# A graph network layer chain on one core: the running total of squares in the first layer is added by VectorE instead of GpSimd

## The chip, the core and the metric

The kernel runs on one core of a Trainium2 chip. The core has TensorE (matmul), VectorE, ScalarE, GpSimd and SyncE, each with its own queue of instructions, which wait for each other by semaphores. The metric is the time of one execution on the device in microseconds (us).

## The reference

Four graph layers follow each other on x of 10000 nodes by 512 features with 10000 edges (sorted by dst); each is added to its input and normalized over the features. The change is in the first:

```
msg = relu(x[src] + edge_attr)
agg = segment_sum(msg, dst, num_segments=N)
h = x + agg
h = relu(h @ W1 + b1) @ W2 + b2
h = x + h
mean = h.mean(axis=0); var = h.var(axis=0)
h = (h - mean) * rsqrt(var + 1e-5) * gamma + beta
```

The mean and variance of each feature run over all nodes. They need the sum of h and the sum of h squared over the nodes, which the kernel gathers while it makes h.

## The kernel before, in words

The nodes are cut into 80 tiles of 128 rows, and the tiles into 20 groups of four. A helper, `pipe`, writes out one queue for each engine: a list of entries (step, lag, index), in which the lag says how many groups behind the newest one the entry works. Two rounds of the pattern are unrolled in a hardware loop, with the first four groups and the drain written out. The order in the list is the order in the queue: an instruction that waits holds up all behind it on its engine.

For each group: GpSimd issues gathers by indirect DMA (L784) of the rows of x and of the edge features, after copying six indices (L799). VectorE adds them (addA on mA, L856; addB on mB, L865) and makes onehots. ScalarE makes relu in a rounded type, and VectorE the rest that was rounded off (lowA, L871; lowB, L876), so that TensorE multiplies in two parts. TensorE sums messages into nodes (L1007 to L1010, psA), VectorE adds x (with_x, hs, L884), TensorE transposes (L1019, psT), ScalarE and VectorE split the result (high_h L981, low_h L889, hT). TensorE does the first product (L1030, psG), ScalarE bias and relu (L972) and the rounded part (L976), VectorE the rest (low_g, gT, L894), TensorE the second product (L1040, psU), and VectorE adds x again (residual, ds, L902). This ds goes to memory by SyncE's queue (L768). VectorE adds it to the running total S1 (total, L908), where `real` masks the rows behind the last node. ScalarE squares it (sq, L989), and GpSimd adds the squares to S2 (L820).

There are four slots of sq. ScalarE's square of a tile waits until the addition of the tile four back is done (`s2_in`), and the residual of a tile waits until ScalarE has read the same slot of ds (`sq_in`). At the end of the loop TensorE waits for both totals and sums them over the 128 rows (L1051); from these, small steps on VectorE and GpSimd make the two factors that the next layer applies. In the profile's rows S stands for S1 as well as S2.

Of the kernel before, what the change touches and what calls it, by code (L numbers as in the profile page):

```python
# [25 lines left out]
ALU = mybir.AluOpType  # L26
# [23 lines left out]
def build(nc, x, ea, src_cols, dst_cols, runs, dst_steps, path, path_right, path_left,  # L50
          leaf_dst, leaf_src, dst_rows, w1, b1, w2, bn_cols, wt, b, wc, bc, wl, bl, out):
    ctx = ExitStack()
    with ctx:
        live = []

        def sem(name):
            live.append(nc.alloc_semaphore(name))
            return live[-1]
# [7 lines left out]
        def sb(scope, name, shape, dt=F32):  # L66
            return scope.enter_context(nc.sbuf_tensor(name, shape, dt))
# [55 lines left out]
        with ExitStack() as s:  # L123
# [62 lines left out]
            with nc.Block() as block:  # L186
                @block.sync
                def _(sp):
                    for i, (to, of) in enumerate(((sc, src_cols), (dc, dst_cols), (steps, dst_steps), (pth, path),
                                                  (pr, path_right), (pl, path_left), (ldst, leaf_dst),  # L190
                                                  (lsrc, leaf_src))):
                        sp.dma_start(to[:], of).then_inc(ld[i], 16)

                    sp.wait_ge(ev["rids_in"], 1)
                    sp.dma_start(rid_dram, sg[:, 2, :]).then_inc(ld[8], 16)
                    sp.wait_ge(ld[8], 16)
# [323 lines left out]
        def wait(eng, semaphore, value):  # L520

            if not (isinstance(value, int) and value <= 0):
                eng.wait_ge(semaphore, value)

        def pipe(eng, stages, count, unroll):

            first = 2 * unroll
            for t in range(first):  # L530
                for f, lag, *more in stages:
                    if t - lag >= 0:
                        f(t - lag, (t - lag) % unroll, (t - lag) // unroll, *more)
            with eng.Fori(2, count // unroll) as r:
                for u in range(unroll):
                    for f, lag, *more in stages:
                        f(r * unroll + (u - lag), (u - lag) % unroll, r + (u - lag) // unroll, *more)
            for t in range(count, count + max(stage[1] for stage in stages)):
                for f, lag, *more in stages:
                    if t - lag < count:  # L540
                        f(t - lag, (t - lag) % unroll, (t - lag) // unroll, *more)
# [138 lines left out]
        NQ, Q = NT // 4, 4  # L680
        with ExitStack() as s:
# [20 lines left out]
            sq = sb(s, "sq", [P, Q, D])  # L702
            real = sb(s, "real", [P, NT])
            S1 = sb(s, "S1", [P, D])
            S2 = sb(s, "S2", [P, D])
# [37 lines left out]
            sq_in = sem("l0_sq_in")  # L743
            s2_in = sem("l0_s2_in")
# [8 lines left out]
            with nc.Block() as block:  # L753
# [20 lines left out]
                @block.gpsimd  # L774
                def _(pool):
                    tp.on_gpsimd(pool)
                    pool.memset(gA[:], 0.0).then_inc(clear, 1)
                    pool.memset(gB[:], 0.0).then_inc(clear, 1)
                    pool.memset(S2[:], 0.0).then_inc(clear, 1)
                    pool.wait_ge(clear, 5)  # L780
                    table_mode = pool.value_load(mode_i[0:1, 0:1], min_val=0, max_val=1)

                    def fetch(into, table, field, v, signal, bound):
                        pool.indirect_dma_start(  # L784
                            out=into, out_offset=None, in_=table,
                            in_offset=bass.IndirectOffsetOnAxis(ap=slotidx[:, v, field:field + 1], axis=0),
                            bounds_check=bound, oob_is_err=False).then_inc(signal, 16)

                    def gather(q, v, r, h):
                        k = q * 2 + h  # L790
                        a, b_ = Q * v + 2 * h, 2 * v + h

                        before, round_ = (0, r) if v else (1, r - 1)
                        for w in (gA_ld, mA_ld):
                            for u in (0, 1):
                                wait(pool, w[Q * before + 2 * h + u], 16 * (round_ + 1))
                        wait(pool, gB_ld[2 * before + h], 16 * (round_ + 1))
                        wait(pool, mB_ld[2 * before + h], 16 * (round_ + 1))
                        nc.gpsimd.tensor_copy(slotidx[:, h, :], IDX[:, bass.ds(k, 1), :].rearrange("p a f -> p (a f)")  # L799
                                              ).then_inc(idx_in, 1)  # L800

                        wait(pool, loA, Q * q + 2 * h + 2 - 2 * Q)
                        wait(pool, loB, k + 1 - Q)
                        wait(pool, idx_in, k + 1)
                        pool.nop().then_inc(idx_seen, 1)
                        for u in (0, 1):
                            fetch(gA[:, a + u, :], x, SRC_A + u, h, gA_ld[a + u], N - 1)
                        with pool.If(table_mode > 0):
                            for u in (0, 1):
                                fetch(mA[:, a + u, :], table0, EID_A + u, h, mA_ld[a + u], NP - 1)  # L810
                        with pool.Else():
                            for u in (0, 1):
                                fetch(mA[:, a + u, :], ea, EID_A + u, h, mA_ld[a + u], N - 1)
                        fetch(gB[:, b_, :], x, SRC_B, h, gB_ld[b_], N - 1)
                        fetch(mB[:, b_, :], ea, EID_B, h, mB_ld[b_], N - 1)

                    def squares(q, v, r, u):
                        wait(pool, sq_in, Q * q + u + 1)
                        wait(pool, s2_in, Q * q + u)
                        nc.gpsimd.tensor_tensor(S2[:], S2[:], sq[:, u, :], ALU.add).then_inc(s2_in, 1)  # L820
                    pipe(pool, [(squares, 3, 0), (gather, 0, 0), (squares, 3, 1), (squares, 3, 2), (gather, 0, 1),
                                (squares, 3, 3)], NQ, 2)
                    pool.wait_ge(bn_var, 1)
                    nc.gpsimd.tensor_tensor(col[:, 3, :], col[:, 1, :], power_of[:, 1:2].to_broadcast([P, DC]),
                                            ALU.pow).then_inc(bn_pow, 1)

                @block.vector
                def _(dve):
                    V = nc.vector
# [74 lines left out]
                    def total(q, v, r, u):  # L904
                        t = Q * q + u
                        dve.wait_ge(d_in, t + 1)
                        dve.wait_ge(s1_in, t + 1)
                        V.scalar_tensor_tensor(out=S1[:], in0=ds[:, u, :], scalar=real[:, bass.ds(t, 1)], in1=S1[:],  # L908
                                               op0=ALU.mult, op1=ALU.add).then_inc(s1_in, 1)
                    pipe(dve, [(with_x, 1, 0), (low_g, 2, 0), (addA, 0, 0), (with_x, 1, 1), (lowA, 0, 0),  # L910
                               (low_g, 2, 1), (addB, 0, 0), (addA, 0, 1), (low_g, 2, 2), (lowB, 0, 0),
                               (lowA, 0, 1), (with_x, 1, 2), (low_g, 2, 3), (with_x, 1, 3),
                               (low_h, 1, 0), (addA, 0, 2), (low_h, 1, 1), (residual, 2, 0), (lowA, 0, 2),
                               (total, 2, 0), (addB, 0, 1), (low_h, 1, 2), (residual, 2, 1), (lowB, 0, 1),
                               (total, 2, 1), (addA, 0, 3), (low_h, 1, 3), (residual, 2, 2), (lowA, 0, 3),
                               (total, 2, 2), (residual, 2, 3), (total, 2, 3)], NQ, 2)

                    n = [0]

# [1031 lines left out]
```

## Time and profile before

| | |
|---|---|
| median of 3 runs | 1792.9 us (1791.68 to 1794.59) |
| profiled execution | 1794.13 us, span 1792.3 us |
| mean granted clock of TensorE | 0.938 |
| busy: TensorE, VectorE, GpSimd, ScalarE | 1540.3, 1469.1, 1038.9, 905.2 us |
| GpSimd's adds of squares, L820 | 80, 106.1 us |

The first layer's loop fills about 203 to 786 us of the span. The busy share of an engine is a mean over all stages. Within a stage the idle time of the engine that is busiest, and the name of what ended it, tell what could be gained.

### The profile page before, as it was taken

Reading aid. Unit: us, or ns where it says so; the run is one execution under the profiler, and the core shown is the slowest. Engines: PE = TensorE matmul, PEld = TensorE weight load, DVE = VectorE, ACT = ScalarE, POOL = GpSimd, SP = SyncE. Lnnn points to the kernel's source line nnn. Section 1 sums busy time; section 2 is a strip of 40 time slices with the busy share of each in tenths; the row PEclk is TensorE's granted clock in tenths of the full one; section 3 lists DMA queues with packets and bytes.
Section 4 is the critical chain, followed back from the end, with each engine's and each line's share of the span. In section 5 each row is a group of like instructions: output and inputs, shape, how many; then the busy total and the mean of one; then the engine's idle time right before and its main releaser. Section 6 shows DMA issues by size and latency. Waiting matters only on the chain. (4 is left out here: it accounts for less than half of the span.)

```text
span 1792.3 us, 32895 instructions
## 1 busy us (share of the span) xinstructions
PE 1540.3 (86%) x6701; PEld 1065.5 (59%) x6701; DVE 1469.1 (82%) x3153; ACT 905.2 (51%) x1732; POOL 1038.9 (58%) x1157
## 2 busy tenths in 40 slices
PE   4721699999999999956999997799997999969996
PEld 2311477877777777744877776333334777745443
DVE  8875688888888888629999994699996888848887
ACT  6921344444444444314766665588873333314555
POOL 4614666756666656216655553765632777767662
PEclk9965799999999999977999999899998999979999
DMA  1004354545454543215766664666641211125554
GB/s 43 0 5 141 96 158 128 165 126 157 129 163 130 155 139 122 71 63 184 226 220 222 211 218 138 182 199 193 188 141 40 50 49 50 49 56 161 174 171 161
DMA packets 152320, 236.45 MB, mean 132 GB/s; under 512 B 30371, under 2 KB 61715, under 8 KB 152272
## 3 DMA queue, kind: packets, MB, share of 16 engines
q1 hardware_dynamic: 119568, 169.01, 29.2%
q0 software_dynamic: 32704, 66.92, 13.2%
q8 instruction: 15, 0.25, 0.1%
q14 instruction: 33, 0.27, 0.0%
HBM read 203.24 MB, written 68.20 MB: 151 GB/s over the span
## 5 line engine op out<-in xcount | busy, mean ns | idle before, releaser
L1040 PE MATMUL psU<-w2p,gT 128*128 128x512 f32 x960 | 243.6, 403 | 17.9 <-DVE gT L894 17.4
L1030 PE MATMUL psG<-hT,w1p 128*128 128x512 f32 x960 | 235.4, 398 | 6.0 <-DVE hT L889 6.0
L1313 PE MATMUL n_psU<-wt_parts,n_xT 128*128 128x512 f32 x960 | 235.2, 394 | 0.0
L1040 PEld LDWEIGHTS psU<-w2p,gT 128*128 128x128 f32 x960 | 175.6, 189 | 65.3 <-DVE gT L894 20.9
L1030 PEld LDWEIGHTS psG<-hT,w1p 128*128 128x128 f32 x960 | 181.7, 190 | 50.2 <-issue 5.7
L1313 PEld LDWEIGHTS n_psU<-wt_parts,n_xT 128*128 128x128 f32 x960 | 181.7, 189 | 38.2
L820 POOL TENSOR_TENSOR S<-S,sq 128x512 f32<-128x512 f32 x80 | 106.1, 1327 | 149.7 <-ACT sq L989 146.5
L1193 POOL TENSOR_TENSOR X<-X,aB 128x512 f32 (+1 forms) x80 | 115.6, 1451 | 28.2 <-DMA X<-d_dram 28.0
L1386 POOL DMA_INDIRECT n_gA<-table,n_idx x80 | 87.2, 1090 | 57.8 <-issue 56.8
L784 POOL DMA_INDIRECT gA<-in_x,slotidx x80 | 87.7, 1096 | 48.4 <-POOL slotidx L799 35.0
L989 ACT ACTIVATE sq<-ds,real 128x512 f32<-128x512 f32 x80 | 58.0, 725 | 114.1 <-DVE ds L902 114.1
L894 DVE TENSOR_TENSOR gT<-gf,gT 128x512 fp32r<-128x512 f32 x80 | 91.9, 1148 | 27.1 <-ACT gT L976 27.1
L961 ACT ACTIVATE pA<-mA 128x512 fp32r<-128x512 f32 x80 | 50.3, 629 | 114.3 <-DVE mA L856 110.8
L1530 PE MATMUL n_psA<-n_gA,n_ohA 128*128 128x512 f32 x160 | 87.2, 627 | 21.9 <-DMA n_gB<-table,n_idx 18.3
L1655 ACT ACTIVATE n_xT<-n_psT 128x512 f32<-128x512 f32 x80 | 47.8, 597 | 115.3 <-PE n_psT L1680 115.3
L1609 POOL TENSOR_TENSOR X<-n_xn,cl 128x512 f32 (+1 forms) x80 | 102.5, 1281 | 0.4 <-DVE n_xn L1115 0.4
L1766 POOL DMA_INDIRECT n_gA<-table,n_idx x80 | 80.3, 1004 | 35.5 <-issue 28.1
L784 POOL DMA_INDIRECT mA<-in_ea,slotidx x80 | 82.6, 1033 | 24.4 <-issue 24.4
L1271 ACT ACTIVATE n_xn<-X,n_nb,n_rs 128x512 f32 (+1 forms) x80 | 65.1, 813 | 53.8 <-DVE n_nb L1250 53.8
L1887 PE MATMUL n_psO<-wls,n_aT 128*128 128x512 f32 x160 | 90.5, 650 | 0.0
L1226 DVE TENSOR_TENSOR n_x<-n_x,cB 128x512 f32<-128x512 f32 x80 | 88.4, 1104 | 0.0
L884 DVE TENSOR_TENSOR hs<-psA,xs 128x512 f32<-128x512 f32 x80 | 55.0, 688 | 39.3 <-PE psA L1010 29.7
(330 smaller groups left out, 4030.4 us busy)
## 6 DMA issues: line engine op xcount, KB each, us to landing
xs<-in_x SPq DMA_DIRECT2D x80, 256.0 KB, 4.6
d_dram<-ds SPq DMA_DIRECT2D x80, 256.0 KB, 4.5
X<-d_dram SPq DMA_DIRECT2D x80, 256.0 KB, 3.5
n_x<-in_x SPq DMA_DIRECT2D x80, 256.0 KB, 2.9
table<-n_h SPq DMA_DIRECT2D x80, 256.0 KB, 3.1
n_y<-table SPq DMA_DIRECT2D x80, 256.0 KB
out_x<-n_xo SPq DMA_DIRECT2D x80, 256.0 KB, 2.1
n_rid<-rid_dram SPq DMA_DIRECT2D x80, 64.0 KB, 2.9
```

Source lines behind the costliest of these rows:

```text
L784: pool.indirect_dma_start(out=into, out_offset=None, in_=table, in_offset=bass.IndirectOffsetOnAxis(ap=slotidx[:, v, field:field + 1], axi ...
L820: nc.gpsimd.tensor_tensor(S2[:], S2[:], sq[:, u, :], ALU.add).then_inc(s2_in, 1)
L894: V.tensor_tensor(gT[:, 1, c, :], gf[:, c % 2, :], gT[:, 0, c, :], ALU.subtract).then_inc(gT_lo, 1)
L1030: last_one = mm(psG[m % 2][:, :], w1p[:, i, c, f], hT[:, j, c, :], start=c + i + j == 0, stop=c + i == DC)
L1040: last_one = mm(psU[u % 2][:, :], gT[:, i, c, f], w2p[:, j, c, :], start=c + i + j == 0, stop=c + i == DC)
L1193: nc.gpsimd.tensor_tensor(state(t), state(t), aB[:], ALU.mult).then_inc(da_in, 1)
L1226: V.tensor_tensor(xl[:, u % 2, :], xl[:, u % 2, :], cB[:], ALU.add).then_inc(xc_in, 1)
L1313: last_one = mm(psU[u % 2][:, :], xT[:, u % 2, i, f], wp[:, j, c, :], start=False, stop=c + i == DC)
L1386: pool.indirect_dma_start(out=into, out_offset=None, in_=table, in_offset=bass.IndirectOffsetOnAxis(ap=slotidx[:, c, k, field:field + 1], ...
L1530: mm(psA[u % 4][:, :], ohA[:, u % Q, :], gA[:, u, :], start=True, stop=False)
L1609: nc.gpsimd.tensor_tensor(state(t), xn[:, u % 2, :], cl[:], ALU.add).then_inc(X_in, 1)
L1887: mm(psO[u % 4][:, :], aT[:, u % Q, :], ws[:], start=True, stop=True).then_inc(O_done, 1)
```

## The change

The entries `squares` are taken out of GpSimd's list, which leaves only the gathers. VectorE's list gets four entries `total_of_squares` of the same lag as the residual: one behind addB of the newest group, one behind the fourth addA, and two at the very end of the pattern. The semaphores are the same. TensorE's, ScalarE's and SyncE's lists stay.

```
-                    def squares(q, v, r, u):
-                        wait(pool, sq_in, Q * q + u + 1)
-                        wait(pool, s2_in, Q * q + u)
-                        nc.gpsimd.tensor_tensor(S2[:], S2[:], sq[:, u, :], ALU.add).then_inc(s2_in, 1)
-                    pipe(pool, [(squares, 3, 0), (gather, 0, 0), (squares, 3, 1), (squares, 3, 2), (gather, 0, 1),
-                                (squares, 3, 3)], NQ, 2)
+                    pipe(pool, [(gather, 0, 0), (gather, 0, 1)], NQ, 2)
...
+                    def total_of_squares(q, v, r, u):
+                        t = Q * q + u
+                        dve.wait_ge(sq_in, t + 1)
+                        wait(dve, s2_in, t)
+                        V.tensor_tensor(S2[:], S2[:], sq[:, u, :], ALU.add).then_inc(s2_in, 1)
...
-                               (total, 2, 0), (addB, 0, 1), (low_h, 1, 2), (residual, 2, 1), (lowB, 0, 1),
-                               (total, 2, 1), (addA, 0, 3), (low_h, 1, 3), (residual, 2, 2), (lowA, 0, 3),
-                               (total, 2, 2), (residual, 2, 3), (total, 2, 3)], NQ, 2)
+                               (total, 2, 0), (addB, 0, 1), (total_of_squares, 2, 0), (low_h, 1, 2), (residual, 2, 1),
+                               (lowB, 0, 1), (total, 2, 1), (addA, 0, 3), (total_of_squares, 2, 1), (low_h, 1, 3),
+                               (residual, 2, 2), (lowA, 0, 3), (total, 2, 2), (residual, 2, 3), (total, 2, 3),
+                               (total_of_squares, 2, 2), (total_of_squares, 2, 3)], NQ, 2)
```

VectorE's queue before, from the fourth addA of a group to the end of the loop's body and beyond it (names as in the text above, S is S1, hT is low_h):

```order
L856 TENSOR_TENSOR mA<-mA,gA 128x512
L859 ISA
L859 TENSOR_SCALAR ohA<-iota,dlA 128x128
L889 TENSOR_TENSOR hT<-psT,hT 128x4x128
L902 TENSOR_TENSOR ds<-psU,xs 128x512
L870 REGISTER_ALU
L871 SCALAR_TENSOR_TENSOR pA<-mA,pA 128x512
L908 ISA
L908 SCALAR_TENSOR_TENSOR S<-ds,real,S 128x512
L902 TENSOR_TENSOR ds<-psU,xs 128x512
L908 ISA
L908 SCALAR_TENSOR_TENSOR S<-ds,real,S 128x512
```

The same place after the change, where line numbers are five lower and the adds to S2 are L910:

```order
L851 TENSOR_TENSOR mA<-mA,gA 128x512
L854 ISA
L854 TENSOR_SCALAR ohA<-iota,dlA 128x128
L910 TENSOR_TENSOR S<-S,sq 128x512
L884 TENSOR_TENSOR hT<-psT,hT 128x4x128
L897 TENSOR_TENSOR ds<-psU,xs 128x512
L865 REGISTER_ALU
L866 SCALAR_TENSOR_TENSOR pA<-mA,pA 128x512
...
L903 SCALAR_TENSOR_TENSOR S<-ds,real,S 128x512
L910 TENSOR_TENSOR S<-S,sq 128x512 x2
L534 REGISTER_ALU
L534 COMPARE_AND_BRANCH
```

One add stands ahead of low_h of the fourth tile, and two stand behind the last total, ahead of the next group's with_x. The first add of the group, behind the second addB (mB) and its onehots, stands after the change so on VectorE's queue:

```order
L862 TENSOR_TENSOR ohB<-iota,dlR 128x256
L910 TENSOR_TENSOR S<-S,sq 128x512
L884 TENSOR_TENSOR hT<-psT,hT 128x4x128
L897 TENSOR_TENSOR ds<-psU,xs 128x512
L870 REGISTER_ALU
L871 SCALAR_TENSOR_TENSOR pB<-mB,pB 128x512
```

It is ahead of low_h of the third tile and of the residual of the second. GpSimd's queue before, at the end of the loop's body (S is S2):

```order
L799 COPY slotidx<-IDX 128x6
L523 REGISTER_ALU x3
L784 DMA gA<-in_x,slotidx 128x512 x2
L808 COMPARE_AND_BRANCH
...
L784 DMA mB<-in_ea,slotidx 128x512
L523 REGISTER_ALU
L820 TENSOR_TENSOR S<-S,sq 128x512
L534 REGISTER_ALU
L534 COMPARE_AND_BRANCH
L820 TENSOR_TENSOR S<-S,sq 128x512 x12
```

After the change no L820 is left, and each gather follows the one before it directly.

## Rows read from the trace of the kernel before

**Rows 1.** Busy us by stretch: length, PE, PEld, DVE, ACT, POOL; clock, DMA share, GB/s

```profile
203.00:786.00 583.00, 561.39 (x2528) 449.68 (x2528) 473.84 (x718) 265.43 (x425) 347.66 (x328) 0.99 0.43 131
```

**Rows 2.** Waits, 225 to 785 us (total, times, longest), and the last in time

```profile
PE psU L1040 <- DVE gT L894: 17.4, 14, 2.2
...
770.61 13.03 PE L1040 MATMUL psU<-w2p,gT 128*128 128x512 f32 x48 [2.22 <-DVE gT L894]
```

**Rows 3.** Order of time (start, us), 449 to 453 us, an undisturbed group

```profile
449.27 0.69 DVE L894 TENSOR_TENSOR gT<-gf,gT 128x512 fp32r<-128x512 f32 x1 [0.77 <-ACT gT L976]
...
451.74 0.99 POOL L784 DMA_INDIRECT mB<-in_ea,slotidx  x1 [0.30 <-issue]
451.84 0.68 DVE L894 TENSOR_TENSOR gT<-gf,gT 128x512 fp32r<-128x512 f32 x1
451.86 1.04 PE L1019 MATMUL psT<-ident,hs 128*128 128x128 f32 x8
452.44 0.68 DVE L884 TENSOR_TENSOR hs<-psA,xs 128x512 f32<-128x512 f32 x1
...
452.65 0.71 PE L1040 MATMUL psU<-w2p,gT 128*128 128x512 f32 x2
452.75 1.31 POOL L820 TENSOR_TENSOR S<-S,sq 128x512 f32<-128x512 f32 x1
```

**Rows 4.** Order of time, 479 to 483 us, the same place in the next group

```profile
479.80 2.20 DVE L894 TENSOR_TENSOR gT<-gf,gT 128x512 fp32r<-128x512 f32 x1
479.85 1.04 PE L1019 MATMUL psT<-ident,hs 128*128 128x128 f32 x8
480.17 1.28 POOL L820 TENSOR_TENSOR S<-S,sq 128x512 f32<-128x512 f32 x1
...
482.06 3.07 PE L1040 MATMUL psU<-w2p,gT 128*128 128x512 f32 x12 [1.17 <-DVE gT L894]
```

**Rows 5.** Order of time, 457 to 461 us, the middle of a group

```profile
457.60 1.41 POOL L820 TENSOR_TENSOR S<-S,sq 128x512 f32<-128x512 f32 x1 [3.54 <-ACT sq L989]
457.78 1.78 DVE L865 TENSOR_TENSOR mB<-mB,gB 128x512 f32<-128x512 f32 x1
...
460.74 0.69 DVE L889 TENSOR_TENSOR hT<-psT,hT 128x512 fp32r<-128x512 f32 x1 [0.85 <-ACT hT L981]
```

**Rows 6.** Groups by line, 225 to 785 us (busy us, mean ns, idle before)

```profile
L894 DVE TENSOR_TENSOR gT<-gf,gT 128x512 fp32r<-128x512 f32 x76 | 89.1, 1173 | 26.3 <-ACT gT L976 26.2
...
L856 DVE TENSOR_TENSOR mA<-mA,gA 128x512 f32<-128x512 f32 x69 | 51.0, 739 | 0.0
...
L865 DVE TENSOR_TENSOR mB<-mB,gB 128x512 f32<-128x512 f32 x35 | 42.6, 1216 | 0.0
```

**Rows 7.** Busy us by stretch: 18 groups, and the undisturbed one of them

```profile
220.69:744.05 523.36, 507.01 (x2305) 406.45 (x2304) 446.19 (x677) 244.93 (x393) 328.19 (x310) 1.00 0.45 139
451.84:479.80 27.96, 27.93 (x129) 22.56 (x128) 24.14 (x39) 13.70 (x22) 19.45 (x19) 1.00 0.51 154
```

**Rows 8.** Order of time, 462 to 470 us, the end of a group

```profile
462.23 0.72 ACT L989 ACTIVATE sq<-ds,real 128x512 f32<-128x512 f32 x1 [1.52 <-DVE ds L902]
...
464.01 0.69 DVE L889 TENSOR_TENSOR hT<-psT,hT 128x512 fp32r<-128x512 f32 x1
...
465.04 2.96 PE L1030 MATMUL psG<-hT,w1p 128*128 128x512 f32 x12
...
467.28 0.72 ACT L989 ACTIVATE sq<-ds,real 128x512 f32<-128x512 f32 x1 [1.14 <-DVE ds L902]
...
469.00 0.69 DVE L884 TENSOR_TENSOR hs<-psA,xs 128x512 f32<-128x512 f32 x1 [0.95 <-PE psA L1010]
```

**Rows 9.** Order of time, 784 to 787 us, the end of the loop

```profile
785.20 1.26 POOL L820 TENSOR_TENSOR S<-S,sq 128x512 f32<-128x512 f32 x1 [1.51 <-ACT sq L989]
```

**Rows 10.** The index copy, all of them (duration ns min/median/max)

```profile
L799 POOL COPY slotidx<-IDX x40: 186/649/655, 157.7 to 704.7; 128x6 int32 x32, 128x6 int32<-128x6 int32 x8
```

**Rows 11.** Busy us by stretch, behind the first layer

```profile
786.00:850.00 64.00, 31.71 (x137) 23.94 (x138) 47.36 (x81) 20.29 (x31) 30.41 (x26) 0.68 0.48 153
```

## The prediction, made before the changed kernel was run

> **What bounds the kernel now.** I read the busy shares first, then the stretch of the first layer alone, then the idle time of TensorE in it, and last single instructions in order of time. The busy shares of the whole span are means over stages and decide nothing here. In the first layer's loop, 203 to 786 us, TensorE is busy 561.39 of 583 us (96%) at a granted clock of 0.99, VectorE 473.84 (81%), ScalarE 265.43 and GpSimd 347.66 [rows 1]. So TensorE sets the pace there, and a change is worth what it takes out of TensorE's gaps. They are nearly all of one kind: TensorE's second product waits for VectorE's `low_g` (gT, L894), 17.4 us in 14 waits. The longest, 2.22 us, is the last, in the drain at 770.61 us, where TensorE has nothing else to do; the other 13 have 15.2 us together, 1.17 us each [rows 2]. They lie in the steady part from 220.69 to 744.05 us, 18 groups of four tiles.
>
> Why `low_g` is late is seen by laying two groups side by side. In the one that begins at 451.84 us the fourth `low_g` takes 0.68 us, and the second product starts 0.79 us after the eight transposes before it (452.65 − 451.86) [rows 3]. In the next group the same instruction takes 2.20 us, and the product starts 2.21 us after them (482.06 − 479.85) [rows 4]. The difference is GpSimd's add of squares, L820: at 452.75 us it starts when `low_g` is over, at 480.17 us it falls into it. `low_g` then ends at 482.00 us, 0.55 us behind the end of the add (481.45 us), which is nearly its own full length: it did its work after the add, not beside it. The descriptor writes of GpSimd (L784) are not the cause: one lies over the unhurt `low_g` (451.74 to 452.73 us) [rows 3]. What a VectorE instruction with two SBUF inputs loses beside L820 is seen elsewhere too: mB (L865) 1.78 us instead of 0.69 at 457.78 us, beside L820 at 457.60 us [rows 5]. So GpSimd, itself idle for long stretches, sets TensorE's gaps through VectorE.
>
> The Trainium skill, "SBUF — State Buffer", section Who interferes with whom, says that a VectorE instruction with two SBUF inputs and a GpSimd instruction that reads SBUF shut each other out for a whole instruction, and that the one issued first keeps the port. This trace agrees with the shutting out (0.55 us behind the add's end) and not with the order: `low_g` is shown 0.37 us ahead of L820 and still ends behind it. Taken to the letter the rule would have the 2.20 us come from something else, and removing L820 would not bring it back: that is the fourth case below.
>
> **What the change removes.** All 80 L820 leave GpSimd. In the groups from 225 to 785 us, gT costs 89.1 us for 76, mB 42.6 us for 35, mA 51.0 us for 69 [rows 6]. At their undisturbed 0.69, 0.69 and 0.68 us these would be 52.4, 24.2 and 46.9 us, so VectorE gets back 36.7 + 18.4 + 4.1 = 59 us. On TensorE's path: a hurt group costs 2.21 − 0.79 = 1.42 us, 13 of them 18.5 us. As a check from the other side: the stretch of 18 groups is 744.05 − 220.69 = 523.36 us, and the undisturbed group is 479.80 − 451.84 = 27.96 us with TensorE busy 27.93 of it [rows 7]. 18 × 27.96 = 503.3 us, which is 20.1 us less. I take 20.1, since it counts TensorE's small gaps too, which the 18.5 leave out.
>
> **What it adds.** 80 adds of 128x512 on VectorE. The trace has none on VectorE; the nearest row is an undisturbed `low_g`, the same operation with two SBUF inputs of this size, at 0.68 us, with the next instruction 0.60 us after its start (451.84 to 452.44 us) [rows 3]. On GpSimd the add took 1.31 us. Floor 0.60, ceiling 1.31; I take 0.61 us, 49 us in all, by the VectorE row. So VectorE's load stays about equal (49 added, 59 given back), 4 × 0.61 = 2.4 us per group against 28 us. What matters is where they stand.
>
> The Trainium skill, "Perfetto Trace Analysis", section Optimizing Scalar/DVE Operations, says that a loaded VectorE can hand work even to GpSimd, but that this may not help since both share a read port. By its first half this change goes the wrong way, with 49 us more on an engine at 81%; by its second half it is right. The trace sides with the second: the adds on GpSimd took 59 us from VectorE [rows 6].
>
> Place one, the add for the first tile of a group, ahead of `low_h` of tile 2. At 460.74 us this `low_h` waited 0.85 us for ScalarE, whose own chain hung on mB's late end (457.78 + 1.78 = 459.56 us) [rows 5]. With mB at 0.69 it ends 1.09 us sooner, and `low_h` can start at 459.65 us. Its add is done by then: mB's 0.60, onehots of 0.4 and the add's 0.61 behind 457.78 us make 459.4 us. Its square is there, as GpSimd's add of the same square started at 457.60 us.
>
> Place two, the second add, ahead of `low_h` of tile 3, the tightest one: it ends at 464.70 us and TensorE's next first product starts at 465.04 us, a slack of 0.34 us [rows 8]. It started 3.27 us after `low_h` of tile 2 (464.01 − 460.74). From 459.65 us on, 3.27 and one add of 0.61 give 463.5 us, 0.5 us sooner than before. Its square ended at 462.95 us (462.23 + 0.72) and moves up with the residual by some 1.1 us, so it is ready at the add's turn, 462.9 us. If the relief from mB were not there, both adds would make `low_h` 1.22 − 0.34 = 0.88 us too late in every group; that is the price kept for the third case.
>
> Place three, the last two adds, at the end of a group. VectorE was idle 0.95 us before with_x (L884) at 469.00 us, and the last square is ready at 468.00 us (467.28 + 0.72) [rows 8], so the last add ends by about 468.8 us: 0.2 us before TensorE's sums let with_x start. Even a late with_x is no loss, since the `low_g` behind it took 1.78 us there beside two L820 and will take 0.69. Then the third `low_g` waits 0.77 us for ScalarE in any case (449.27 us), and from there on the order is as in the undisturbed group [rows 3].
>
> Place four, the end. GpSimd's last add starts with its square at 785.20 us and ends at 786.46 us [rows 9]. On VectorE two adds are left at that time, ending at about 785.15 + 0.61 + 0.68 = 786.4 us. No gain, no loss.
>
> GpSimd then only issues gathers. Each no longer stands behind adds that waited for ScalarE's squares, so it runs about a group earlier, limited by `lowA`. Nothing waited for the gathers in the loop (mA and mB have 0.0 us idle before them [rows 6]), so this is worth nothing. What stays beside VectorE is L799, a copy of six integers, 0.19 us at its shortest and 0.65 median [rows 10]. It may fall on a `low_g`. In the undisturbed group `low_g` ends at 452.52 us and TensorE starts at 452.65 us [rows 3], so up to 0.2 us per group could show: 0 to 18 × 0.2 = 3.6 us. I take 0 and keep the 3.6 for the range. Behind the layer, TensorE's clock is granted 0.68 on average over 786 to 850 us, at its lower level of 1.2 GHz in part of it [rows 11]; everything there starts 20 us earlier, and I allow ±2 us, an estimate, for the clock's levels falling otherwise.
>
> Sum against the profiled execution: 1794.1 − 20.1 = 1774.0 us (its span is 1792.3, with 1.8 us around it). The median of the runs is 1.2 us below the profiled execution, which gives 1772.8; I say 1773.
>
> **The rivals.** First, the forecast: gaps gone, 1773, own range 1769.5 to 1777. Second, half a gain: the adds shift VectorE's order so that another wait replaces part of the 1.42 us, say half: 1792.9 − 10 = 1783. For it speaks that VectorE is busy 24.14 us in an undisturbed group of 27.96 [rows 7]; against it that each place above finds a wait already there. Third, slower: the relief does not reach `low_h` of tile 3, because the adds wait for ScalarE's squares at the head of VectorE's queue, with `low_h` and the residual add behind them. It decides once `low_h` is more than 0.34 us later than now; at 0.88 us a group it costs 18 × 0.88 = 15.8 us, and if `low_g` stays late too the time is 1808.7. Against it speak the ready times worked out above. Fourth, nothing: the 2.20 us of `low_g` has another cause and the adds hide in VectorE's waits, 1793; the row of mB beside L820 [rows 5] speaks against it.
>
> **How the numbers follow.** 0.2% of this time is 3.6 us, about what a measurement can tell. Forecast 0.76, half gain 0.12, slower 0.07, nothing 0.05. Faster is the first two, 0.88; same 0.05; slower 0.07. The range of 8 in 10 takes the forecast's own and reaches to the half gain: 1769.5 to 1784.
>
> **What would show it.** In the changed profile gT's mean falls from 1173 to about 690 ns, mB's from 1216 to about 690; TensorE's wait for gT shrinks from 17.4 us to the drain's 2.2; the adds of S2 stand on VectorE at about 0.68 us; the groups come every 27.96 us; GpSimd's L784 go on about a group ahead. It would be wrong if TensorE's first product waits for hT in each group, if VectorE waits for ScalarE's sq, or if gT stays at 2.2 us with no GpSimd add beside it.

## The result, and the profile after

| | before | changed |
|---|---|---|
| median of the timed runs | 1792.29 us | 1767.96 us (1765.13 to 1771.12) |
| ratio to before | | 0.9863 (0.9843 to 0.9883) |
| both measured again later | 1792.91 us | 1773.59 us, ratio 0.9886 (0.9864 to 0.9908) |
| profiled execution, span | 1792.3 us | 1765.6 us |

The forecast was 1773 us, with a range of 1769.5 to 1784 us. The change is faster by 24.3 us, and the first median lies 1.5 us below the range; the second lies at the forecast. The two differ by 5.6 us, which is more than the 1.5 us, so the profile has to tell what of it belongs to the change. It will show that the second median meets the forecast by luck.

Busy time by stretch of the changed kernel, in the columns of [rows 1], for the 18 steady groups, the drain up to the column sums, and all behind them:

```profile
221.31:720.77 499.46, 499.46 (x2305) 407.25 (x2304) 429.79 (x749) 246.92 (x393) 235.25 (x236) 1.00 0.48 145
720.77:763.40 42.63, 37.34 (x162) 29.59 (x160) 23.44 (x35) 13.13 (x20) 0.00 (x0) 0.96 0.13 50
763.40:1765.60 1002.20, 896.82 (x3782) 575.57 (x3782) 837.56 (x1913) 543.58 (x1043) 591.70 (x685) 0.95 0.48 149
```

The 18 groups took 523.36 us before [rows 7] and take 499.46 us: 23.9 us less. TensorE is busy all of that time. The stretch behind the first layer, whose code is unchanged, was this before:

```profile
786.60:1792.30 1005.70, 899.17 (x3782) 575.82 (x3782) 842.37 (x1913) 543.78 (x1043) 593.18 (x685) 0.95 0.48 148
```

It is 3.5 us shorter after. With 0.6 us lost ahead of the groups (they begin at 221.31 instead of 220.69 us) and 0.1 us in the drain, 23.9 + 3.5 − 0.6 − 0.1 is the 26.7 us between the spans.

Groups by line in the changed kernel, 225 to 761 us (busy us, mean ns | idle before), against [rows 6]:

```profile
L910 DVE TENSOR_TENSOR S<-S,sq 128x512 f32<-128x512 f32 x78 | 53.5, 686 | 2.0
L889 DVE TENSOR_TENSOR gT<-gf,gT 128x512 fp32r<-128x512 f32 x76 | 52.1, 685 | 25.2 <-ACT gT L978 25.2
...
L851 DVE TENSOR_TENSOR mA<-mA,gA 128x512 f32<-128x512 f32 x69 | 47.4, 687 | 0.0
...
L860 DVE TENSOR_TENSOR mB<-mB,gB 128x512 f32<-128x512 f32 x35 | 24.0, 685 | 0.0
```

`low_g` (gT) goes from 1173 to 685 ns, mB from 1216 to 685, mA from 739 to 687. They give VectorE back 37.0 + 18.6 + 3.6 = 59 us, as worked out; its new adds take 686 ns each. The same place as in [rows 3] and [rows 4], in order of time:

```profile
443.33 0.68 DVE L889 TENSOR_TENSOR gT<-gf,gT 128x512 fp32r<-128x512 f32 x1
443.35 1.03 PE L1021 MATMUL psT<-ident,hs 128*128 128x128 f32 x8
...
444.14 3.04 PE L1042 MATMUL psU<-w2p,gT 128*128 128x512 f32 x12
...
450.20 0.69 DVE L910 TENSOR_TENSOR S<-S,sq 128x512 f32<-128x512 f32 x1
...
450.60 5.85 PE L1042 MATMUL psU<-w2p,gT 128*128 128x512 f32 x24
451.14 0.69 DVE L884 TENSOR_TENSOR hT<-psT,hT 128x512 fp32r<-128x512 f32 x1 [0.25 <-ACT hT L983]
...
455.00 0.68 DVE L884 TENSOR_TENSOR hT<-psT,hT 128x512 fp32r<-128x512 f32 x1
...
456.28 2.95 PE L1032 MATMUL psG<-hT,w1p 128*128 128x512 f32 x12
```

The second product starts 0.79 us after the transposes. What the reader should look at is the row of 24 matmuls, the second products of tiles 3 and 4. From its start to the first product behind it there are 5.68 us (450.60 to 456.28). In the group that the prediction called undisturbed it was this, before:

```profile
459.11 6.09 PE L1040 MATMUL psU<-w2p,gT 128*128 128x512 f32 x24
...
461.35 0.68 DVE L902 TENSOR_TENSOR ds<-psU,xs 128x512 f32<-128x512 f32 x1
...
462.15 2.62 PEld L1040 LDWEIGHTS psU<-w2p,gT 128*128 128x128 f32 x12 [0.44 <-issue]
...
465.04 2.96 PE L1030 MATMUL psG<-hT,w1p 128*128 128x512 f32 x12
```

5.93 us for the same work, and no idle time of the matmuls is shown, since the profile draws a matmul's end later than the next one's start (in the changed kernel the row of 24 ends at 450.60 + 5.85 = 456.45 us, and the next starts at 456.28). A quarter microsecond of waiting was hidden inside one row. TensorE's weight loads (PEld) show where it sits. In the changed kernel one row of 24 loads goes with the 24 matmuls. Here it is broken after twelve, where tile 3 ends: the loads for tile 4 begin at 462.15 us, after 0.44 us without a load and 0.12 us behind the end of the residual of tile 2 (461.35 + 0.68 = 462.03 us). In the changed kernel that residual ends at 452.43 us, some 1.0 us before the thirteenth matmul's turn.

The explanation put to the test below: there are two accumulators psU, and the second product of tile 4 waits in the code until the residual of tile 2 has read the one that it needs. GpSimd's first add held mB, ScalarE's pB waited for mB, ScalarE's high half of tile 3 stood behind pB, `low_h` of tile 3 waited for that, and the residual of tile 2 stood behind `low_h`.

### The profile page after: what moved, and what is told of

Read it like the earlier page. It is cut to its first block and busy times, and to the rows that moved or that the text cites. A ratio compares the mean times of both kernels' runs of the same rounds, so it can differ in the third digit from the quotient of the medians.

```text
span 1765.6 us, 32831 instructions
## 1 busy us (share of the span) xinstructions
PE 1530.1 (87%) x6701; PEld 1066.0 (60%) x6701; DVE 1452.7 (82%) x3233; ACT 907.0 (51%) x1732; POOL 937.8 (53%) x1077
## 5 line engine op out<-in xcount | busy, mean ns | idle before, releaser
L1042 PE MATMUL psU<-w2p,gT 128*128 128x512 f32 x960 | 239.5, 402 | 2.2 <-DVE gT L889 2.2
L784 POOL DMA_INDIRECT gA<-in_x,slotidx x80 | 93.8, 1173 | 170.8 <-issue 158.9
L879 DVE TENSOR_TENSOR hs<-psA,xs 128x512 f32<-128x512 f32 x80 | 55.0, 688 | 38.1 <-PE psA L1012 18.6
L1540 PE MATMUL n_psF<-X,cB 128*128 (+1 forms) x160 | 82.7, 605 | 3.1 <-ACT X L1504 3.1
L1689 PE MATMUL n_psU<-wcs,n_xT 128*128 128x128 f32 x640 | 84.4, 275 | 0.0
```

The source lines that it names most:

```text
L784: pool.indirect_dma_start(out=into, out_offset=None, in_=table, in_offset=bass.IndirectOffsetOnAxis(ap=slotidx[:, v, field:field + 1], axi ...
L1042: last_one = mm(psU[u % 2][:, :], gT[:, i, c, f], w2p[:, j, c, :], start=c + i + j == 0, stop=c + i == DC)
L1540: mm(psF[:, :], kh[:, u % 2, :], state(t), start=first_one, stop=last_one).then_inc(F_done, 1)
L1689: last_one = mm(psU[u % 2][:, 0:HID], xT[:, u % 2, c * P:(c + 1) * P], ws[:, c, :], start=c == 0, stop=c == DC - 1)
```

## Experiments

**Is the add on VectorE free, and is 27.75 us TensorE's own pace?** First, nobody adds:

```
-                        nc.gpsimd.tensor_tensor(S2[:], S2[:], sq[:, u, :], ALU.add).then_inc(s2_in, 1)
+                        pool.nop().then_inc(s2_in, 1)
```

> The adds of squares are left out on every engine (GpSimd only waits where it added); S2 holds a constant, so the factors of the first layer are not the reference's. Theory A (VectorE's adds are free in the changed kernel, TensorE's own pace is 27.75 us a group): a group takes 27.75 us as in the changed kernel, the time is 1767 to 1768 us, and the fourth low_g takes 0.69 us. Rival B (the adds on VectorE cost something that a kernel without any would get back): groups of 27.6 us or less, 1765 us or less. Rival C (the early gathers of the changed kernel brought part of the gain; here they stay late): groups of about 27.96 us, 1772 us.

Busy time by stretch, its 18 groups:

```profile
222.19:721.64 499.45, 499.45 (x2305) 407.68 (x2304) 387.73 (x676) 246.92 (x393) 227.44 (x238) 1.00 0.47 145
```

499.45 us against 499.46 with 80 adds on VectorE, which is busy 387.73 instead of 429.79 us: theory A. The adds cost nothing in the loop, and 499.45 / 18 = 27.75 us is what is left when nothing disturbs. The gathers are late here, so this speaks against rival C too. The median, 1763.57 us (ratio 0.9849, 0.9833 to 0.9866), lies where rival B had it, but its interval overlaps the changed kernel's, and without adds TensorE's wait at the end of the loop is shorter as well, 1.70 instead of 3.06 us. What decides is the stretch, and it speaks against B.

**Which add costs what?** GpSimd keeps its adds, but for the fourth tile of a group, then for the fourth and the first:

```
+                        if u in (3,):      # then: (0, 3)
+                            pool.nop().then_inc(s2_in, 1)
+                        else:
                             nc.gpsimd.tensor_tensor(S2[:], S2[:], sq[:, u, :], ALU.add).then_inc(s2_in, 1)
```

> The kernel before with GpSimd's add of the squares of each group's fourth tile left out (a quarter of S2 is missing), the other three kept. Theory A: only this add falls into the fourth low_g; without it the 13 waits of 1.42 us go, mB stays at 1.78 us, and every group takes the 27.96 us of the group undisturbed so far: 18.5 to 20 us faster than before, about 1773 us. The psU products of tiles 3 and 4 (24 matmuls) still take 5.93 us from their first start to the next first product, 0.25 more than in the changed kernel. Rival B (27.96 us was already TensorE's pace, and the rest of the gain comes with work that left GpSimd altogether): the same time, but the 24 matmuls at 5.68 us would speak against A and for B.

The middle of a group in order of time:

```profile
450.44 1.40 POOL L823 TENSOR_TENSOR S<-S,sq 128x512 f32<-128x512 f32 x1 [4.87 <-ACT sq L992]
450.61 1.78 DVE L868 TENSOR_TENSOR mB<-mB,gB 128x512 f32<-128x512 f32 x1
...
451.95 6.08 PE L1043 MATMUL psU<-w2p,gT 128*128 128x512 f32 x24
...
457.87 2.96 PE L1033 MATMUL psG<-hT,w1p 128*128 128x512 f32 x12
```

Its busy time by stretch, the 18 groups:

```profile
221.14:725.39 504.25, 503.46 (x2305) 405.92 (x2304) 426.00 (x676) 245.01 (x393) 305.67 (x292) 1.00 0.47 144
```

> As the last, and the add of the first tile left out too (half of S2 is missing). Theory A: mB is no longer held, takes 0.69 us, the residual of the second tile comes 1.1 us sooner and the 24 matmuls take 5.68 us: 27.75 us a group, 3.8 us less over 18 groups than with only the fourth left out, about 1769 us. Rival B (the hidden quarter microsecond has to do with the early gathers or the code of the queues): the groups stay at 27.96 us, 1773 us. Rival D (the two adds left, shifted by 1.3 us, now fall on another VectorE instruction on the path): groups of 28 us or more.

The same place in the kernel without the fourth and the first add, in order of time:

```profile
449.37 0.68 DVE L868 TENSOR_TENSOR mB<-mB,gB 128x512 f32<-128x512 f32 x1
...
450.70 5.85 PE L1043 MATMUL psU<-w2p,gT 128*128 128x512 f32 x24
...
456.38 2.95 PE L1033 MATMUL psG<-hT,w1p 128*128 128x512 f32 x12
```

Its busy time by stretch, the 18 groups:

```profile
221.42:720.88 499.46, 499.46 (x2305) 407.64 (x2304) 391.26 (x676) 245.80 (x393) 287.24 (x274) 1.00 0.47 145
```

The first takes 504.25 us, 19.1 less than before, and the 24 matmuls take 5.92 us (451.95 to 457.87) with mB at 1.78 us: the forecast's own term. The second takes 499.46 us, mB 0.68, and the 24 matmuls 5.68 us. So the add of the first tile alone is worth 4.8 us: about 0.22 us in each of 17 groups, and 1.1 us in the last of the 18, which took 28.88 us between the starts of its transposes and the next ones. The medians, 1771.06 us (0.9891, 0.9874 to 0.9907) and 1766.20 us (0.9873, 0.9854 to 0.9892), stand in the same order. Two of four adds stay on GpSimd in the second kernel and fall on other instructions (the first `low_g` takes 0.94 us), at no cost. Rivals B and D fall.

**Did the early gathers help?** The changed kernel, but GpSimd waits for the squares between its gathers as it did before:

```
+                    def squares(q, v, r, u):
+                        wait(pool, sq_in, Q * q + u + 1)
+                        pool.nop().then_inc(pace, 1)
+                    pipe(pool, [(squares, 3, 0), (gather, 0, 0), (squares, 3, 1), (squares, 3, 2), (gather, 0, 1),
+                                (squares, 3, 3)], NQ, 2)
```

> The changed kernel, with GpSimd waiting for ScalarE's squares between its gathers as before, but adding nothing: the gathers are issued as late as before, the adds are on VectorE. Theory A (the port only): the same time as the changed kernel, 1768 us, groups of 27.75 us. Rival C (earlier gathers give the 0.2 us a group beyond the forecast): groups of 27.96 us, 1772 us.

Busy time by stretch, its 18 groups:

```profile
222.27:721.71 499.44, 499.44 (x2305) 407.66 (x2304) 431.10 (x748) 246.79 (x393) 247.50 (x238) 1.00 0.48 145
```

499.44 us, median 1768.68 us (ratio 0.9883, 0.9864 to 0.9903). The time at which the gathers are issued is worth nothing, as forecast. Rival C falls.

**What on GpSimd shuts VectorE out?** The kernel before, with the add replaced by a copy of the squares (reads and writes SBUF, 618 ns), and by a memset (only writes, 528 ns):

```
+                        pool.nop().then_inc(pace, 1)
+                        nc.gpsimd.tensor_copy(spare[:], sq[:, u, :]).then_inc(s2_in, 1)
```

```
+                        pool.nop().then_inc(pace, 1)
+                        pool.memset(spare[:], 0.0).then_inc(s2_in, 1)
```

> The kernel before with GpSimd's add replaced by a copy of the squares to a spare tile (one input read from SBUF, nothing summed; S2 holds a constant, so the factors of the first layer are not the reference's). Theory A (VectorE's instructions with two SBUF inputs are shut out by any GpSimd instruction that reads SBUF): where the copy falls on gT or mB these end about 0.55 us behind the copy's end; how often depends on the copy's length. If it takes about as long as the add, it is 1790 us as before; if it takes half, mB is about 1.2 us long and the time is between 1768 and 1785 us. Rival G (it is the second input or the load of an add that does it): gT and mB stay at 0.69 us.

With the copy, in order of time:

```profile
446.18 0.62 POOL L823 COPY spare<-sq 128x512 f32<-128x512 f32 x1
446.61 0.74 DVE L897 TENSOR_TENSOR gT<-gf,gT 128x512 fp32r<-128x512 f32 x1
...
452.50 0.62 POOL L823 COPY spare<-sq 128x512 f32<-128x512 f32 x1 [5.70 <-ACT sq L992]
452.57 1.10 DVE L868 TENSOR_TENSOR mB<-mB,gB 128x512 f32<-128x512 f32 x1
...
480.88 0.68 DVE L868 TENSOR_TENSOR mB<-mB,gB 128x512 f32<-128x512 f32 x1
480.89 1.15 POOL L823 COPY spare<-sq 128x512 f32<-128x512 f32 x1 [6.97 <-ACT sq L992]
```

Its busy time by stretch, the 18 groups:

```profile
221.62:727.01 505.39, 502.27 (x2305) 407.72 (x2304) 401.90 (x677) 247.03 (x393) 286.39 (x310) 1.00 0.47 144
```

> The kernel before with GpSimd's add replaced by a memset of a spare tile (it only writes SBUF; nothing summed, S2 holds a constant). Theory A (the read side of the port is what is shared): no stretched gT, mB or mA, groups of 27.75 us, 1768 us less some for the missing adds at the end, although the memsets (about 0.52 us) fall on the same instructions. Rival H (any GpSimd access shuts VectorE out, reads or writes): mB at about 1.0 us or more, gT too, and groups above 27.75 us.

With the memset, in order of time:

```profile
448.84 0.53 POOL L823 MEMSET spare<- 128x512 f32 x1 [7.42 <-ACT sq L992]
448.91 0.69 DVE L868 TENSOR_TENSOR mB<-mB,gB 128x512 f32<-128x512 f32 x1
```

Its busy time by stretch, the 18 groups:

```profile
220.97:720.41 499.44, 499.44 (x2305) 407.51 (x2304) 386.92 (x676) 246.94 (x393) 264.23 (x310) 1.00 0.47 145
```

With the copy, mB ends at 453.67 us, 0.55 us behind the copy's end (453.12), and gT at 447.35, again 0.55 behind (446.80). With the memset, which like the copy starts 0.07 us ahead of mB, mB takes 0.69 us, and the 18 groups take 499.44 us, 6.0 us less than with the copy. So it is GpSimd's reading of SBUF, where the tiles of both engines lie, not its being busy and not its writing: rivals G and H fall. The Trainium skill, "SBUF — State Buffer", section Who interferes with whom, states just that for VectorE instructions with two SBUF inputs. Medians of two runs each: 1774.26 us with the copy, 1766.44 us with the memset.

The copy's last two rows show the exclusion from the other side. There mB starts 0.01 us ahead of the copy. It takes its usual 0.68 us, and now the copy takes 1.15 instead of 0.62 us. In this trace the 8 mBs that start ahead of a copy are unhurt, with copies of 0.93 to 1.16 us, and the 10 that start behind one take 1.10 us. In the trace of before, one mB starts 0.11 us ahead of the add and takes 0.69 us, and the add takes 1.72 us. In all of these, who starts first goes first, and the other waits.

**Where is the slack on VectorE?** The adds twice, at the same places, and then the add of the fourth tile moved ahead of the fourth `low_g`:

```
+                        V.tensor_tensor(spare[:], S2[:], sq[:, u, :], ALU.add).then_inc(twice, 1)
                         V.tensor_tensor(S2[:], S2[:], sq[:, u, :], ALU.add).then_inc(s2_in, 1)
```

```
-... (with_x, 1, 2), (low_g, 2, 3), (with_x, 1, 3), ... (total_of_squares, 2, 2), (total_of_squares, 2, 3)]
+... (with_x, 1, 2), (total_of_squares, 3, 3), (low_g, 2, 3), (with_x, 1, 3), ... (total_of_squares, 2, 2)]
```

> The changed kernel with every add of squares made twice on VectorE, the first time into a spare tile: 80 adds more, each 0.61 us, at the same four places. Theory A (only place two has a limit): low_h of the third tile loses its 0.25 us wait and comes 0.36 us later, low_h of the fourth 0.97 us later, against a slack of 0.60 us between its end (455.68) and TensorE's first product (456.28); so 0.37 us or a little more per group, groups of 28.1 us, 6 to 8 us over 18 groups, about 1775 us. Rival E (VectorE as a whole is near its limit): the 2.44 us per group show in large part, groups of 29 us or more, 1790 us. Rival F (there is more slack than counted): groups stay at 27.75 us, 1768 us.

The doubled adds, in order of time, TensorE and one row of ScalarE:

```profile
449.45 1.03 PE L1024 MATMUL psT<-ident,hs 128*128 128x128 f32 x8
...
450.60 3.07 PE L1045 MATMUL psU<-w2p,gT 128*128 128x512 f32 x12
...
457.10 5.83 PE L1045 MATMUL psU<-w2p,gT 128*128 128x512 f32 x24
...
463.13 3.07 PE L1035 MATMUL psG<-hT,w1p 128*128 128x512 f32 x12 [0.20 <-DVE hT L886]
...
470.88 0.63 ACT L966 ACTIVATE pA<-mA 128x512 fp32r<-128x512 f32 x1 [3.13 <-DVE mA L853]
```

Its busy time by stretch, the 18 groups:

```profile
220.85:736.05 515.20, 509.10 (x2305) 406.78 (x2304) 468.41 (x820) 242.65 (x393) 246.11 (x236) 1.00 0.46 140
```

515.20 us, 0.87 us per group more than the changed kernel instead of the 0.37 expected; median 1785.97 us (0.9967, 0.9952 to 0.9983). At 28.6 us a group it lies between theory A (28.1) and rival E (29 or more). The 0.37 is there: the first product starts 6.03 us after the 24 matmuls began (457.10 to 463.13) instead of 5.68. The rest of the miss is at the end of the pattern, which I had called free. There the second product starts 1.15 us after the transposes instead of 0.79, another 0.36. The row of ScalarE shows the way: pA waits 3.13 us for mA, which stands behind the last adds and with_x in VectorE's queue. In ScalarE's queue this pA is ahead of the relu of the next piece of the first product. That relu starts 1.65 us behind the start of the sums that follow the piece (469.76 and 471.41 us), against 0.20 us in the changed kernel (462.77 and 462.97), and through it the later `low_g` come late. Of the remaining 0.16 us, 0.12 lie in the first product of tile 4 itself, from its start to the sums behind it: 2.91 us (463.13 to 466.04) against 2.79 (456.28 to 459.07). Only 0.04 us stay without a place. None of the theories had the path through mA; it is read from the rows, and no run tests it alone.

> The changed kernel with the add of each group's fourth tile not at the end of the pattern but one step later, directly ahead of the fourth low_g. VectorE does the same work as in the changed kernel. Theory A (what counts is where it stands): low_g ends 0.13 us before TensorE needs it (444.01 and 444.14), so an add of 0.61 us ahead of it costs about 0.5 us per group, groups of 28.2 us, 9 us over 18 groups, about 1777 us. Rival F (more slack than counted): 27.75 us and 1768 us.

The add ahead of the fourth `low_g`, in order of time:

```profile
446.82 0.68 DVE L910 TENSOR_TENSOR S<-S,sq 128x512 f32<-128x512 f32 x1
446.84 1.03 PE L1021 MATMUL psT<-ident,hs 128*128 128x128 f32 x8
447.42 0.68 DVE L889 TENSOR_TENSOR gT<-gf,gT 128x512 fp32r<-128x512 f32 x1
...
448.16 3.06 PE L1042 MATMUL psU<-w2p,gT 128*128 128x512 f32 x12 [0.29 <-DVE gT L889]
```

Its busy time by stretch, the 18 groups:

```profile
220.97:730.38 509.41, 504.77 (x2311) 408.65 (x2310) 428.24 (x748) 246.93 (x393) 231.81 (x236) 1.00 0.47 142
```

28.30 us per group, 0.55 more than the changed kernel, for one add in four moved to another place; 28.2 was expected. Median 1780.03 us (0.9930, 0.9903 to 0.9956). Of the 0.55 us TensorE's row shows 0.29 as idle: read the distance of starts (448.16 − 446.84 = 1.32 instead of 0.79), not the idle time alone.

**Could the adds have stayed on GpSimd, in another order?** The kernel before, the fourth add directly behind the third:

```
-                    pipe(pool, [(squares, 3, 0), (gather, 0, 0), (squares, 3, 1), (squares, 3, 2), (gather, 0, 1),
-                                (squares, 3, 3)], NQ, 2)
+                    pipe(pool, [(squares, 3, 0), (gather, 0, 0), (squares, 3, 1), (squares, 3, 2),
+                                (squares, 3, 3), (gather, 0, 1)], NQ, 2)
```

> The kernel before with GpSimd keeping all its adds, in another place of its own queue only: the add of the fourth tile stands directly behind that of the third, ahead of the second gather instead of behind it. Theory A (what cost time is where GpSimd's adds fall, not that GpSimd does them): no add falls on the fourth low_g, gT there is 0.69 us, the 13 waits are gone; mB is still held by the first add, so groups of 27.96 us as without the fourth add, about 504 us for 18 groups and 1772 us. Rival B (GpSimd's adds cost as many VectorE microseconds anywhere): the three adds in a row push the first low_g, addA and with_x late, another wait opens, groups of 29 us or more, 1785 us or more.

The retimed adds on GpSimd, in order of time:

```profile
470.06 1.76 DVE L894 TENSOR_TENSOR gT<-gf,gT 128x512 fp32r<-128x512 f32 x1
471.74 1.78 DVE L856 TENSOR_TENSOR mA<-mA,gA 128x512 f32<-128x512 f32 x1
...
473.55 0.63 ACT L961 ACTIVATE pA<-mA 128x512 fp32r<-128x512 f32 x1 [3.56 <-DVE mA L856]
...
482.00 3.06 PE L1040 MATMUL psU<-w2p,gT 128*128 128x512 f32 x12 [0.67 <-DVE gT L894]
```

Its busy time by stretch, the 18 groups:

```profile
221.67:741.58 519.91, 508.10 (x2305) 406.47 (x2304) 440.85 (x676) 243.04 (x393) 343.80 (x310) 1.00 0.45 140
```

I expected 504 us and was wrong: 519.91 us, and a median of 1791.35 us (0.9983, 0.9967 to 0.9999), so nearly nothing gained. The fourth `low_g` is itself unhurt now (0.68 us), but TensorE still waits for it, in 17 of the groups, for about 0.65 us each. The three adds in a row hold the first `low_g` and then mA, and by the path just read (mA, ScalarE's pA, the relus behind it) the fourth `low_g` starts late. It is rival B's way, at 28.9 us a group. A retiming of GpSimd's queue can move the stall, and this one did.

**A version with less at the end of the loop,** beside the changed kernel on one chip: VectorE's add for the third tile ahead of the fourth residual.

```
-... (total, 2, 2), (residual, 2, 3), (total, 2, 3), (total_of_squares, 2, 2), (total_of_squares, 2, 3)]
+... (total, 2, 2), (total_of_squares, 2, 2), (residual, 2, 3), (total, 2, 3), (total_of_squares, 2, 3)]
```

> The changed kernel with VectorE's add for the third tile ahead of the fourth tile's residual instead of behind its total. Theory A: in the loop nothing waits for it, groups stay at 27.75 us; at the end of the loop one add less stands behind the last total, TensorE's wait for S goes from 3.06 to about 2.45 us. 0.6 us less than the changed kernel, which the timed runs will hardly show (1767 against 1768 us). Rival I (the residual 0.6 us later delays the second product's slot or ScalarE's last square): groups above 27.75 us.

> The changed kernel itself once more, beside the last one on the same chip. All theories: 0.985 to 0.988 of before, about 1768 us, groups of 27.75 us. If its time falls within 1 us of the last kernel's, the two are the same by time and only the profile tells them apart.

Both have 18 groups of 499.44 us in all. The wait at the column sums, in order of time, is this in the version, and 3.06 us in the changed kernel:

```profile
761.96 2.13 PE L1053 MATMUL psA<-ones,S 128*128 128x1 f32 x16 [2.36 <-DVE S L910]
```

0.7 us less, 0.6 was expected, and the groups did not grow: rival I falls. The medians are 1769.41 us (0.9864, 0.9840 to 0.9889) and 1773.59 us (0.9886, 0.9864 to 0.9908). That is 4.2 us, of which the profile gives the version 0.7. The rest is outside the change, and the profiles show where. The drain took 40.40 us in the version at a granted clock of 1.00 and 42.65 us in the changed kernel at 0.95, so 1.5 us go with the clock (42.65 − 40.40 − 0.7). Behind the column sums the same code takes 1005.04 us in the version and 1007.59 in this second profile of the changed kernel, and took 1002.20 us in the first. Of these last 5.4 us, 1.3 lie in the column sums themselves: their 16 matmuls take 3.55 us here at a granted clock of 0.50, and took 2.23 us at 0.82.

A part of the rest can be placed. Take the 800th to the 1200th matmul behind the column sums, in the second layer, first in the kernel before, then in the first profile of the changed kernel:

```profile
988.29:1073.73 85.44, 83.40 (x401) 65.81 (x400) 83.95 (x130) 56.01 (x95) 48.90 (x48) 1.00 0.68 216
965.14:1046.91 81.77, 81.44 (x402) 66.19 (x401) 78.47 (x130) 56.37 (x95) 49.67 (x48) 1.00 0.72 226
```

The clock is 1.00 in both, the work is the same, and one takes 3.7 us longer. VectorE has the same 130 instructions, is busy 83.95 and 78.47 us, and is almost never idle in the slower one. The version takes 81.85 us for these matmuls and the changed kernel's second profile 84.03, with VectorE busy 77.45 and 82.55 us. So VectorE's instructions last longer in one execution than in another, and TensorE follows. GpSimd adds there too (L1193, 1.38 us each), so the exclusion found above is the likely reason; no run here tests that.

## Why the prediction was wrong, by its own steps

**The mechanism** of the stall was right: GpSimd's reads held VectorE's two-input instructions, the fourth `low_g` made TensorE wait, and with the adds gone from GpSimd that wait is gone. Leaving out that one add gave 19.1 us in the stretch, against the 18.5 to 20.1 us of the sum.

**The step that failed is the size of the undisturbed group,** 27.96 us, taken as TensorE's own pace because TensorE was busy 27.93 us of it [rows 7]. The pace is 27.75 us, shown by five kernels within 0.02 us over 18 groups (changed, no adds, two adds left, gathers paced, memset). 18 × 0.21 = 3.8 us were missing from the sum: 23.9 us measured, 20.1 forecast. That alone moves the forecast from 1773 to 1769.2 us, just below the range. The cause was in the prediction's own rows: mB at 1.78 us [rows 5] was seen, and its relief was used only as cover for VectorE's adds. That mB's lateness already reached TensorE, through the residual and the accumulator it frees, I did not ask, since no idle time of the matmuls was shown there. Removing the first add on top of the fourth gave it back: 19.1 us for the fourth and 4.8 us for the first are the whole 23.9 us.

**The rest of the miss** is outside the first layer: 3.5 us less in the stretch behind it in the first profile. There the prediction allowed ±2 us, and gave the clock as the reason. Both failed. Four executions of this code, shown or named above, took 1002.20 to 1007.59 us, and all thirteen profiled ones 1001.0 to 1007.6, whatever was changed ahead of it. And between before and the first profile the difference arises where the clock is granted in full in both, with VectorE's instructions. The changed kernel's own two profiles lie 5.4 us apart there, so no run shows the 3.5 us to be an effect of the change. That the second median, 1773.59 us, meets the forecast is luck: its groups take 499.44 us as well, and the 5.4 us more behind them make up for the term that was missing.

**The adds' cost** was sized right: 686 ns each as shown, 0.60 us from the start of one to the next instruction (454.40 to 455.00 us), and none of it on the path. Place one and place two went as counted: `low_h` of tile 3 waits 0.25 us for ScalarE, that of tile 4 ends 0.60 us ahead of TensorE's first product (455.68 and 456.28 us), 0.34 before. Place three cost nothing, but its working was wrong twice. Both adds stand behind the last total, which ended at 468.05 us in the kernel before (L908, 467.30 + 0.75), so two of them, 0.6 us each, end at about 469.2 us and not at 468.8. In the changed kernel they do hold with_x back: it starts 0.60 us after the last of the sums starts (459.75 to 460.35), against 0.49 before (468.51 to 469.00), and is 0.1 to 0.2 us late in nearly every group. And the reason given for not minding ("even a late with_x is no loss") does not hold in general: the doubled adds cost 0.36 us a group through mA and ScalarE's queue. Place four was right, with 42.63 us from the last steady group to the column sums against 42.55 before.

**The gathers** run about a group earlier (90 us ahead of the same group's transposes instead of some 59), and this is worth nothing. The index copies cost nothing: the 3.6 us kept for them were not needed. The rivals for a half gain, for no gain and for slower did not occur; the slower one's mechanism, a late `low_h` of the last tile, is real, as the doubled adds show, but decides only with twice the work.

**The rule of the Trainium skill,** "SBUF — State Buffer", section Who interferes with whom, held in its core, and the copy and memset bear it out by the side that is read. For the order (who is issued first keeps the port) the prediction said that the trace did not agree, from one instruction: `low_g` starts 0.37 us ahead of GpSimd's add and still ends behind it [rows 4]. That was too quick. The mBs above follow the order in both directions. In the traces of before and of the copy, the instructions that start ahead and still lose are all of one kind: the fourth `low_g` (13 times, before) and `lowA` (10 times, with the copy), and each time GpSimd's instruction follows within 0.1 us on the issue of a gather. Whether GpSimd's claim is earlier there than its shown start, no run here separates.

## What to carry to other kernels

A stretch in which the busiest engine shows no idle time may still hold waits: compare the distance between starts of the same instructions in two groups, above all where a row merges many matmuls. When an engine beside the path holds one instruction on it, list every instruction that it holds and follow each to the bounding engine, also those whose relief you meant to spend elsewhere. An addition is cheap or dear by its place in the queue (0 or 0.55 us for the same instruction here), and a helper engine's place is no safer: its reads of SBUF move the stall to whatever they fall on.

## What the runs showed of the hardware that I had not expected

GpSimd's memset of 128x512, overlapping a VectorE add with two SBUF inputs, left that at 0.69 us, while a copy of the same size made it 1.10 us and an add 1.78 us; with the copy and the add VectorE ended 0.55 us behind GpSimd. The wait goes both ways: where VectorE's add started 0.01 us ahead, the copy took 1.15 instead of 0.62 us. And code that the change does not touch took from 1001.0 to 1007.6 us in thirteen profiled executions, so a difference of 4 us between two kernels of this length says nothing until the stretches are compared. One stretch of it took 85.44 and 81.77 us at a granted clock of 1.00 in both.
